# Candidate slots of a sparse attention in three sets of node tiles in place of two, with gathers rotating over six PSUM banks

### What does this kernel compute?

```python
def gat_layer(x, graph, W, b):
    h = x @ W
    s = jnp.einsum('bnd,bmd->bnm', h, h) * graph
    s = jnp.where(s == 0.0, NEG_INF, s)          # NEG_INF = -1e16
    a = jax.nn.softmax(s, axis=2)
    return jnp.einsum('bnm,bmd->bnd', a, h) + b
heads = jax.vmap(lambda W, b: gat_layer(flow_x, graph, W, b))(Wh, bh)   # 8 heads of 128
...
_w = (1.0 + jnp.arange(1024, dtype=jnp.float32)) ** (-0.5)
_w = _w / _w.mean()
_pij = jnp.clip(0.00390625 * _w[:, None] * _w[None, :], 0.0, 1.0)
_a = jax.random.uniform(jax.random.fold_in(_gk, 2), (1024, 1024)) < _pij
_a = jnp.logical_or(_a, jnp.eye(1024, dtype=bool))
```

### What was edited?

The eight tiles form three sets, of 3, 3 and 2 tiles, with 47, 47 and 34 slots; the sum stays 128. `Sel` has 47 slots for each tile, of which the last two tiles use 34. Twelve gather units of 376 or 272 columns take the place of eight of 512, and they go through banks 0 to 5 in turn, so a unit waits for the copy of the unit six before it. ScalarE and VectorE take the copies in turn. The transpositions use banks 6 and 7. The first step's scores are issued ahead of the last two groups of transpositions, and VectorE's last copy of turned values comes after the first two maxima.

```diff
-QUADS = 2
-CAP = 64
-COLS = QUADS * CAP
+SETS = ((0, 3), (3, 6), (6, 8))
+CAPS = (47, 47, 34)
+SET_AT = (0, 47, 94)
+COLS = sum(CAPS)
...
-        Sel = sb("Sel", [P, T * 2 * OCTS, CAP, 8], bf16, scope=l2)
+        picks = sb("picks", [P, T * N * 4], bf16, scope=l2)
+        Sel = picks[:, 0:T * 2 * OCTS * CAPS[0] * 8].rearrange("p (g c b) -> p g c b", c=CAPS[0], b=8)
...
-                        for quad in range(QUADS):
-                            q0, q1 = quad * TT, (quad + 1) * TT
+                        for q0, q1 in SETS:
...
-                FIRST = 36
-
-                def choose(ks):
+                def choose(ks, tiles):
+                    of = pos[:, 0:tiles * GROUPS].rearrange("p (o b) -> p o b", b=8)
                     for k in ks:
-                        nc.vector.tensor_scalar(Sel[:, :, k, :], pos[:, :].rearrange("p (o b) -> p o b", b=8),
-                                                float(k + 1), None, ALU.is_equal)\
+                        nc.vector.tensor_scalar(Sel[:, 0:tiles * 2 * OCTS, k, :], of, float(k + 1), None, ALU.is_equal)\
                             .then_inc(v_["chosen"], 1)
-                choose(range(FIRST))
+                choose(range(CAPS[2]), T)
                 v_out(2)
-                choose(range(FIRST, CAP))
+                choose(range(CAPS[2], CAPS[0]), SETS[1][1])
...
                     for q in range(T):
-                        quad = q // TT
-                        at = blk % 2 * 2 * COLS + quad * 2 * CAP
+                        s, cap = q // 3, CAPS[q // 3]
+                        at = blk % 2 * 2 * COLS + 2 * SET_AT[s]
...
-                            mm = nc.tensor.matmul(bank[blk // 2][32 * j:32 * j + 32, at:at + 2 * CAP],
-                                                  adjM[:, q, r0:r0 + 2 * ROWS], Sel[:, g0, :, 2 * j:2 * j + 2],
+                            mm = nc.tensor.matmul(bank[blk // 2][32 * j:32 * j + 32, at:at + 2 * cap],
+                                                  adjM[:, q, r0:r0 + 2 * ROWS], Sel[:, g0, 0:cap, 2 * j:2 * j + 2],
...
                 def gathered(u):
-                    o, quad = divmod(u, QUADS)
+                    o, s = divmod(u, 3)
                     if u < 4:
                         eng.wait_ge(q_["far_s"] if u % 2 == 0 else q_["far_v"], u // 2 + 1)
                     elif u == 4:
                         eng.wait_ge(q_["y_s"], HEADS // 2)
                         eng.wait_ge(q_["y_v"], HEADS // 2)
-                    for i in range(TT):
-                        q = quad * TT + i
+                    elif u >= 6:
+                        eng.wait_ge(q_["xc_s"] if u % 2 == 0 else q_["xc_v"], (u - 6) // 2 + 1)
+                    (q0, q1), cap = SETS[s], CAPS[s]
+                    for q in range(q0, q1):
                         for j, part in enumerate((p1, p2, p3)):
                             for par in range(2):
                                 g0 = (q * 2 + par) * OCTS + o
-                                mm = nc.tensor.matmul(bank[u][half(par), :], part[:, q, :], Sel[:, g0, :, :],
-                                                      start=i == 0 and j == 0, stop=i == TT - 1 and j == 2)
+                                mm = nc.tensor.matmul(bank[u % 6][half(par), 0:8 * cap], part[:, q, :], Sel[:, g0, 0:cap, :],
+                                                      start=q == q0 and j == 0, stop=q == q1 - 1 and j == 2)
                     mm.then_inc(q_["gathered"], 1)

                 def neighbours_turned(v):
                     if v % 2 == 0:
-                        eng.wait_ge(q_["xc_s"], v // 2 + 1)
-                        eng.wait_ge(q_["xc_v"], v // 2 + 1)
+                        last = 3 * (v // 2) + 2
+                        eng.wait_ge(q_["xc_s"], last // 2 + 1)
+                        eng.wait_ge(q_["xc_v"], (last + 1) // 2)
+                    if v >= 2:
+                        eng.wait_ge(q_["vt_s"] if v % 2 == 0 else q_["vt_v"], v // 2)
                     for i in range(WIDE):
-                        mm = nc.tensor.transpose(bank[v][:, i * P:(i + 1) * P], Xc[:, v * WIDE + i, :], ident[:, :])
+                        mm = nc.tensor.transpose(bank[6 + v % 2][:, i * P:(i + 1) * P], Xc[:, v * WIDE + i, :], ident[:, :])
                     mm.then_inc(q_["vt"], 1)
                 for o in range(OCTS):
-                    for quad in range(QUADS):
-                        gathered(QUADS * o + quad)
+                    for s in range(3):
+                        gathered(3 * o + s)
                     if o >= 1:
                         for i in range(2):
                             neighbours_turned(2 * (o - 1) + i)
-                for i in range(2):
-                    neighbours_turned(2 * (OCTS - 1) + i)
...
                 scores(0)
+                for i in range(2):
+                    neighbours_turned(2 * (OCTS - 1) + i)
                 for s in range(STEPS + 1):
...
                 for o in range(OCTS):
-                    eng.wait_ge(q_["gathered"], QUADS * o + 1)
-                    dst, src = gathered_to(QUADS * o)
-                    nc.scalar.activation(dst, src, ACT.Copy).then_inc(q_["xc_s"], 1)
+                    for u in range(3 * o + o % 2, 3 * o + 3, 2):
+                        eng.wait_ge(q_["gathered"], u + 1)
+                        dst, src = gathered_to(u)
+                        nc.scalar.activation(dst, src, ACT.Copy).then_inc(q_["xc_s"], 1)
...
                 def checked():
                     eng.wait_ge(v_["g_sq"], 1)
-                    st.did(nc.vector.tensor_reduce(bad[:, 0:1], pos[:, :], X, ALU.max))
+                    st.did(nc.vector.tensor_reduce(bad[:, 0:1], pos[:, 0:SETS[2][0] * GROUPS], X, ALU.max))
+                    st.did(nc.vector.tensor_reduce(bad[:, 4:5], pos[:, SETS[2][0] * GROUPS:], X, ALU.max))
...
-                    nc.vector.tensor_copy(dst, src).then_inc(q_["xc_v"], 1)
+                    for u in range(3 * o + 1 - o % 2, 3 * o + 3, 2):
+                        eng.wait_ge(q_["gathered"], u + 1)
+                        dst, src = gathered_to(u)
+                        nc.vector.tensor_copy(dst, src).then_inc(q_["xc_v"], 1)
...
-                eng.wait_ge(q_["vt"], 2 * OCTS)
-                dst, src = turned_to(2 * OCTS - 1)
-                nc.vector.tensor_copy(dst, src).then_inc(q_["vt_v"], 1)
...
                 for par in range(2):
                     top(0, par)
+                eng.wait_ge(q_["vt"], 2 * OCTS)
+                dst, src = turned_to(2 * OCTS - 1)
+                nc.vector.tensor_copy(dst, src).then_inc(q_["vt_v"], 1)
```

More of the change, by code:

```diff
@@ L133, in gnn_stack @@
         adj16_in = nc.alloc_semaphore(name="adj16_in")
-        bad = sb("bad", [P, 4])
+        bad = sb("bad", [P, 5])
         b2_rep = sb("b2_rep", [P, P])
@@ L1053, in _ @@
                         eng.wait_ge(v_["g_out"], 2)
-                        for quad in range(QUADS):
-                            q0, q1 = quad * TT, (quad + 1) * TT
+                        for q0, q1 in SETS:
                             nc.tensor.matmul(bank[3][:, q0 * GROUPS:q1 * GROUPS], tri[:, :], anyb[:, q0:q1, :],
-                                             start=quad == 0, stop=False, skip_group_check=True)
-                            for back in range(1, TT):
+                                             start=q0 == 0, stop=False, skip_group_check=True)
+                            for back in range(1, q1 - q0):
                                 mm = nc.tensor.matmul(bank[3][:, (q0 + back) * GROUPS:q1 * GROUPS], ones16[:, :],
-                                                      anyb[:, q0:q1 - back, :], start=False, stop=quad == QUADS - 1 and back == TT - 1,
-                                                      skip_group_check=True)
+                                                      anyb[:, q0:q1 - back, :], start=False,
+                                                      stop=q1 == T and back == q1 - q0 - 1, skip_group_check=True)
                         mm.then_inc(v_["pos"], 1)
@@ L1161, in _ @@
                 eng.wait_ge(v_["base"], 1)
-        far = sb("far", [P, 2 * OCTS, QUADS, CAP, 2], bf16, scope=l2)
+        far = sb("far", [P, 2 * OCTS, COLS, 2], bf16, scope=l2)
         p1, p2, p3 = (sb(n, [P, T, F], bf16, scope=l2) for n in ("p1", "p2", "p3"))
@@ L1201, in _ @@
                 eng.wait_ge(v_["mask"], 2 * T)
-                eng.wait_ge(v_["chosen"], CAP)
+                eng.wait_ge(v_["chosen"], CAPS[0])
                 for blk in range(OCTS):
@@ L1261, in scores @@
                         eng.wait_ge(v_["rep"], T)
[L1262 to L1265, removed]
+                    if s >= 2:
                         eng.wait_ge(q_["weights"], 2 * WIDE * (s - 1))
@@ L1276, in scores @@
                                                   rep[:, b % 8, :, :].rearrange("p h r -> p (h r)"),
-                                                  far[:, par * OCTS + b // 8, :, :, b % 2], start=False, stop=i == WIDE - 1,
```

(33 more changed lines are left out.)

### What does the profiler show before the change?

One profiled execution on the slowest core, in us unless ns is written; L12 is line 12 of the kernel. 1 busy time (PEld: TensorE's weight loads), 2 busy tenths in 40 slices (PEclk: granted clock), 3 DMA queues, 4 the chain that ended last, 5 costly groups with the idle time before them and its releaser, 6 DMA issues.

```text
span 278.1 us, 6464 instructions; the slowest of 8 cores (271.5 to 278.1 us)
## 1 busy us (share of the span) xinstructions
PE 238.7 (86%) x2361; PEld 157.4 (57%) x2361; DVE 168.3 (60%) x439; ACT 117.3 (42%) x304; POOL 33.9 (12%) x64
## 2 busy tenths in 40 slices
PE   7878996999778989989999969898579968988791
PEld 7657444768677656664745557676422224457630
DVE  3676685486552989764973365678345558753521
ACT  3421521253314554153122358999735547660100
POOL 5500255474041000000000000000000000000000
PEclk9997797799757999999999997999999999999999
DMA  6996000000006900000000000000069000000001
GB/s 175 306 345 213 4 6 8 1 2 4 0 0 104 200 4 0 0 2 2 4 2 0 0 2 4 0 2 2 0 224 382 0 0 2 2 0 2 1 4 44
DMA packets 2058, 14.28 MB, mean 51 GB/s; under 512 B 224, under 2 KB 224, under 8 KB 736
## 3 DMA queue, kind: packets, MB, share of 16 engines
q1 hardware_dynamic: 1872, 11.64, 12.5%
q0 software_dynamic: 144, 2.10, 3.8%
HBM read 15.57 MB, written 0.26 MB: 57 GB/s over the span
## 4 chain that ended last, share of the span: by engine, by line
PE 47%; DVE 13%; issue 5%; ACT 5%; DVEq 0%; ACTq 0%
PE ps L1239 8%; PE ps L1032 5%; PE ps L1576 3%; DVE OT L1122 3%; PE ps L1623 3%; PE ps L1195 3%; PE ps L1289 3%; PE ps L1585 3%; DVE Sel L1713 3%; PE ps L1219 3%; PE ps L218 3%; PE ps L1269 2%; PE ps L1018 2%; PE ps L1299 2%; ACT adjM L1376 2%
## 5 line engine op out<-in xcount | busy, mean ns | idle before, releaser
L1376 ACT ACTIVATE adjM<-ps,nmax 128x128 f32<-128x128 f32 x64 | 22.9, 390 | 2.1 <-DVE nmax L1457 2.1
L1032 PE MATMUL ps<-adjT,hn 128*64 128x256 f32 x192 | 21.4, 381 | 0.0
L1239 PE MATMUL ps<-Sel,p 128*64 128x512 bf16 x192 | 21.3, 380 | 0.0
L1032 PEld LDWEIGHTS ps<-adjT,hn 128*64 128x64 f32 x192 | 13.5, 137 | 7.2 <-issue 0.7
L1289 PE MATMUL ps<-ident,adjM 128*128 128x128 f32 x64 | 10.4, 288 | 7.1 <-DVE adjM L1465 7.0
L1239 PEld LDWEIGHTS ps<-Sel,p 128*64 128x64 bf16 x192 | 10.6, 110 | 9.8 <-issue 0.6
L1696 DVE SCALAR_TENSOR_TENSOR Sel<-Sel 128x512 f32<-128x512 f32 x16 | 10.3, 688 | 8.7 <-ACT Sel L1657 8.7
L1376 ACT ACTIVATION_READ_ACCUMULATOR adjM<-ps,nmax 128x1 f32 x64 | 14.8, 231 | 0.0
L1657 ACT ACTIVATE Sel<-ps,w_s 128x512 f32<-128x512 f32 x16 | 10.0, 687 | 9.9 <-PE ps L1585 9.9
L415 POOL TENSOR_TENSOR dd<-dd,beta 128x640 f32<-128x640 f32 x8 | 10.9, 1370 | 22.8 <-DVE beta L878 13.1
L1153 DVE TENSOR_SCALAR Sel<-pos 128x512 bf16<-128x512 bf16 x64 | 13.1, 285 | 0.1
(11 more groups left out here) (318 smaller groups left out, 503.0 us busy)
## 6 DMA issues: line engine op xcount, KB each, us to landing
adjT<-adj_t SPq DMA_DIRECT2D x8, 1024.0 KB, 11.6
adj<-adj_n POOLq DMA_DIRECT2D x1, 2048.0 KB, 14.8
w_s<-w SPq DMA_DIRECT2D x1, 1701.0 KB, 21.6
w_s<-w SPq DMA_DIRECT2D x1, 704.5 KB, 7.8
w_s<-w SPq DMA_DIRECT2D x1, 257.0 KB, 3.2
xs<-x SPq DMA_DIRECT2D x1, 256.0 KB, 2.8
out<-adj SPq DMA_DIRECT2D x1, 256.0 KB, 3.3
```

What stands on the lines that cost most here:

```text
L1032: mm = nc.tensor.matmul(hid_in[a][half(par), :], hn[:, q, :], adjT[:, q, at:at + HALF // 2], start=False, stop=q == T - 1, skip_group_chec ...
L1239: mm = nc.tensor.matmul(bank[u][half(par), :], part[:, q, :], Sel[:, g0, :, :], start=i == 0 and j == 0, stop=i == TT - 1 and j == 2)
L1376: nc.scalar.activation(Pb[:, s % 2, par, i, :], bank[2 * (s % 2) + par][:, i * COLS:(i + 1) * COLS], ACT.Exp, bias=top_g[:, s, par, i:i + ...
```

### What were the times without the change?

| | |
|---|---|
| median of 3 runs | 278.03 us (277.54 to 279.6) |
| the profiled execution's own time | 279.67 us |
| its span on the slowest core | 278.1 us |
| spans of the 8 cores | 271.5 to 278.1 us |
| TensorE matmul busy | 238.7 us (86%) |
| VectorE busy | 168.3 us (60%) |
| ScalarE busy | 117.3 us (42%) |
| GpSimd busy | 33.9 us (12%) |

### What happened to the run time?

The kernel now needs 2.9% less time.

The changed kernel takes 270.44 us (median of 5 runs, 270.28 to 275.73) against 279.60 us for the kernel before in the same comparison. The ratio is 0.9707, with a 95% interval of 0.9639 to 0.9774: faster by 2.9%, or 8.2 us of 280, with an interval from 6.3 to 10.1 us. In some executions of either kernel the cores of a die show a lower granted clock and take longer; the ratio and the means of spans leave these out, which for the changed kernel are two of five (275.43 and 275.73 us).

The account below looks back on a forecast made before the run. TensorE was taken to bound the kernel where the change acts; gathers 6.3 to 6.7 us and order 1.3, less 0.7 for VectorE's copy and 0.7 for ScalarE's, summed to 6.3 us: 271.7 us, between 269.3 and 274.6.

Parts of the forecast that it names:

- the prediction's main step: Gathers on TensorE: 2800 columns for 4096 over the eight tiles, 14.4 us by columns in place of 21.1, gain 6.3 to 6.7 us.
- the floor of 66 ns: Gathers: the narrowest matmuls may meet a floor near the 66 ns of the small products, plus 0.4 us.
- Comparisons on VectorE are off the path: Slot comparisons: about 4 us less of VectorE, but the last began before the distances, so nothing counted.
- The distances gain nothing: Distance matmuls: columns shrink from 128 to 94 or 68, but 31 ns each was well above their columns; nothing counted.
- A wait for VectorE's first copy, 0.7 us: Transpositions after an octet's gathers, ending about 142.9: they wait for VectorE's copy, about 0.8 us long; minus 0.7 us.
- The new order, 1.3 us gained: Last gather to first scores, 2.34 us before: only the older transpositions, 1.0 us, stand between; gain 1.3 us.
- 0.7 given back: Between first scores and first exponentials: ScalarE's last copy of turned values comes there; minus 0.7 us.
- The rest only moves forward: Attention steps and after: they keep 128 columns, so they only start earlier, with no term of their own.
- The danger, a flag raised: A row exceeds 47 or 34 candidates and the dense branch runs 72 items, over 600 us; given little chance.

### Why was the prediction right in its main term and where it missed?

The forecast was 271.7 us, between 269.3 and 274.6, from a gain of 6.3 us; 270.44 us was measured, a gain of 8.2.

**The main cause.** The gain comes from the number of columns that the gathers send through TensorE. They pass 2800 columns over the eight tiles in place of 4096, and 48 matmuls fell from 5.30 to 3.68 us on the path that sets the end; the four octets give 6.5 us. With only the gathers put back to 512 columns in the changed kernel, the stretch from the first gather to the first scores went from 19.4 to 24.15 us and the kernel to 278.67 us, 0.997 of the kernel before (some 1.7 us of its rise come of a clearing which that experiment adds ahead of the neighbour sums). With only the gathers narrowed in the kernel before, that stretch went from 25.5 to 19.9 us. This was the prediction's main step, 6.3 to 6.7 us by columns, and it was right; the floor of 66 ns that I feared for the narrowest was not met: 144 matmuls of 376 and 48 of 272 columns average 76.7 ns, where columns alone, from 110 ns for 512, give 75, and in the trace the pairs of 272 columns start 116 ns apart, 58 ns for each matmul.

**Comparisons on VectorE are off the path: right.** With all 64 comparisons made again, 3.5 us of VectorE, they still ended 2.6 us ahead of the distances, and no stretch up to the first scores changed by over 0.1 us in the median of the cores.

**The distances gain nothing: wrong.** The distances are matmuls of 32 output rows, four side by side in the array. I read 31 ns for each from the trace, called that well above what their columns need, and counted nothing for making them narrower. Narrowing only them in the kernel before cut 128 of them from 3.9 to 2.8 us, twice, and the stretch from the first distance to the first gather from 17.8 to 16.1 us, exactly as in the changed kernel. The columns fell to 0.68 of their number and the time to 0.72. The second half gave all of its 1.1 us, the first only 0.6, since the head products behind it wait for ScalarE's copy of the transposed layer norm (1.38 us before, 1.66 us after). The missed term is 1.7 us.

The Trainium skill, "TensorE: Matmul & The Clock Gate", in "Why this matters for your kernels", tells of 2.38 times the speed from three column strips of 32 at 512 columns, less than the number of strips. The trace here has less still, at four strips and 128 columns: bf16 matmuls of 128 columns over the whole array (L1275 of the kernel before) start 59 ns apart, those on a strip 30 ns, twice as fast.

**A wait for VectorE's first copy, 0.7 us: right in kind, 1 us short.** TensorE waited 1.7 us, from the end of the second octet's gathers at 134.67 to the transpositions at 136.38. The prediction took it that VectorE would reach that copy as long after the first gather as before, 6.9 us. It reached it after 8.1 us (135.45 less 127.36), because the quicker distances brought the gathers forward while VectorE's tests of the adjacency stayed where they were: the same missed term again. With the distances alone made narrower in the kernel before it was 8.1 us too. Leaving out four of VectorE's eight passes over the adjacency removed the wait and 1.8 us of the stretch (19.43 to 17.67). So a speed-up on one engine comes back as a wait for another that had been just in time.

**The new order, 1.3 us gained: right; 0.7 given back: too much.** The first scores now come ahead of the last transpositions, and in return ScalarE's last copy of turned values comes between first scores and first exponentials. With the gathers at their old width and so without that wait, the new order left 24.15 us from first gather to first scores where the kernel before has 25.50, which is 1.35 us. Undoing the order in the changed kernel cost 1.6 us, since there the transpositions share banks and wait another 0.4 us for a copy. Given back were 0.4 us, not 0.7: on core 7 the first exponential came 2.76 us after the first scores (146.79 to 149.55), before the change 2.40 us (161.04 to 163.44); ScalarE's copy runs for the most part while VectorE takes the first maximum.

**"The rest only moves forward": nearly.** From the first scores to the next stage the cores took 47.1 us on average in place of 46.1. The granted clock is where this shows. On core 4, the same work in three windows before the change, and then after it: engines' busy time, granted clock, DMA share, GB/s.

```profile
156.50:170.00 13.50, 10.91 (x104) 9.13 (x104) 7.76 (x15) 8.98 (x44) 0.00 (x0) 0.75 0.01 3
170.00:190.00 20.00, 18.23 (x228) 14.64 (x228) 14.79 (x30) 18.59 (x85) 0.00 (x0) 1.00 0.00 1
190.00:203.30 13.30, 8.22 (x69) 5.51 (x66) 5.39 (x12) 7.72 (x25) 0.00 (x0) 0.87 0.14 41
```

```profile
146.30:160.00 13.70, 11.62 (x129) 9.75 (x128) 8.58 (x18) 9.98 (x47) 0.00 (x0) 0.88 0.01 2
160.00:180.00 20.00, 18.07 (x226) 14.26 (x222) 15.43 (x31) 18.85 (x85) 0.00 (x0) 1.00 0.01 1
180.00:194.00 14.00, 9.20 (x52) 5.29 (x52) 4.47 (x10) 6.38 (x23) 0.00 (x0) 0.65 0.17 58
```

Before, the granted clock was 0.75 at the start of the attention and 0.87 at its end; after, 0.88 and 0.65. The low level (1.2 of 2.4 GHz) moved to the end of the stage and lasted somewhat longer there. Over the eight cores the time of this stretch follows its granted clock. Before, the four cores at 0.89 took 46.7 to 46.9 us, the three at 0.925 45.4 to 45.7, the one at 0.96 44.7; after, the six at 0.86 took 47.6 to 47.8 and the two at 0.96 45.3 and 45.5. At 0.96 the stretch is thus some 0.7 us longer, by one core before and two after; of that ScalarE's copy is 0.4. With half of VectorE's tests left out, and so without TensorE's wait, the granted clock stayed at 1.0 over the first 15 us of the attention on all eight cores and the stretch took 45.3 us on average. That the wait brought the clock down is not shown: with the order put back, five cores stayed at 1.0 behind the same wait.

**The sum.** Corrected, it is 6.5 us for the gathers, 1.7 for the distances, 1.3 for the order and 0.1 ahead of the distances, less 1.7 for VectorE's copy and 0.4 for ScalarE's: 7.5 us, where 6.3 were predicted. The means of all stretches in the two profiles give 7.1 us, and the measured ratio 8.2 us, between 6.3 and 10.1. The step that failed is the one on the distances: 1.7 us missed, of which 1.0 came back as the longer wait. That the forecast lay within 1.3 us of the measured time is in part luck, as these two errors go against each other. What stays open is the last 0.7 to 1.1 us: the cores reach the first neighbour sum after 83.9 us on average in one kernel and 85.8 in another, though their code is the same up to there, and the slowest of eight cores sets the time. In each of the eight profiled kernels that is the core which reaches the first neighbour sum last; in seven of them it did so after 88.6 to 90.6 us, with a granted clock of 0.66 over the 20 us ahead of it.

**The danger, a flag raised.** It did not happen with these inputs. The price I gave, over 600 us, did not follow from its own terms: 72 items of four passes of 1.2 us are 346 us. A kernel whose features were falsified ran the dense branch and needed 1684.94 us, 1,406 more.

### What carries over to other kernels?

Where matmuls on 64-column halves or 32-column strips follow each other on the path, count their moving columns, and trust a floor only once two widths have shown it: here one width alone suggested that 30 ns was a floor, and it was not. Set capacities by what the data needs per set, not by powers of two, if the overflow is caught. When TensorE becomes faster, look for the engine that was just in time before; here VectorE's side work gave back 1.7 of 8 us, and it was a test that nothing in this stretch uses. Look also at what an experiment adds for its own sake: a clearing of spare memory on GpSimd, meant to be free, held VectorE and put 1.7 us on the path.

### What did the runs show of the hardware that I had not expected?

- bf16 matmuls on four column strips of 32 took 30 ns each at 128 columns and 22 ns at 94 and 68 mixed (87.5 on average). The difference, 8.5 ns for 40.5 columns, is 0.21 ns for each column, half of the 0.42 ns of one column at 2.4 GHz (an estimate from these two widths): the pace of two abreast, not of four.
- On column halves of 64, with a weight load ahead of each, 512, and then 376 and 272 columns mixed, took 110 and 76.7 ns each: the 106 to 110 ns that the trace gives for each load stayed hidden down to there.
- While GpSimd cleared 128x6152 bf16 (5.22 us), three small VectorE instructions that began 1.6 us into it and take 0.14 to 0.33 us elsewhere all ended with it, after 3.5 to 3.7 us.
- With the same code up to the first neighbour sum, its start differed between profiled kernels by up to 1.9 us in the mean of the cores, more than most terms of the sum; the stretch from the first gather to the first scores repeated to 0.1 us over all cores of a kernel. Small terms had to be read from the stretches.
